# Cross-attention on one core: bias units 2048 columns wide, scores in two PSUM banks, a quarter of 15 units added by TensorE

## The edit

A unit is now 2048 columns wide: 32 a step instead of 64, in two buffers instead of four of half the width. The bias sum takes four PSUM banks and the scores two, so each half of the scores is written into the same two banks, and VectorE's half-maxima alternate with its two adds of a slot. In slots 0 to 14 TensorE adds the last 512 columns of the odd unit, and VectorE the other 1536; the even units and the last one are VectorE's whole. The portions of the mix are 32 a step of the same size, starting seven half slots after the pair's first slot begins. ScalarE makes the exponentials at the end of its slot, behind both units; the small results are taken out of PSUM in the slot after; GpSimd's lower part is made in two halves with a semaphore each; 15 diagonals of weights stand in place of 6. In the last step the second half of the scores uses two of the bias sum's banks.

```diff
-UNITS = 2 * K
-BY_TENSOR = tuple(4 * j for j in range(NH) if j % 4)
-NDIAG = len(BY_TENSOR) // 2
+UNITS = K
+PAIRS = NH // 2
+BY_TENSOR = tuple(2 * j + 1 for j in range(NH - 1))
+QUARTERS = len(BY_TENSOR)
+REST = T - 512
+MIX_LAG = 7
...
-    unit = sbuf(mem, "unit", [128, 4, T // 2])
+    unit = sbuf(mem, "unit", [128, 2, T])
...
-    diag = sbuf(mem, "diag", [128, NDIAG, 128])
-    ps_s = psum(mem, "ps_s", [128, T])
-    ps_g = psum(mem, "ps_g", [128, T // 2])
+    diag = sbuf(mem, "diag", [128, QUARTERS, 128])
+    ps_s = psum(mem, "ps_s", [128, T // 2])
+    ps_g = psum(mem, "ps_g", [128, T])
...
+        def lower_of(kind, s, j):
             pool.wait_ge(upper_part, at(s, NH, j + 1))
             if kind != FIRST or j >= 2:
                 pool.wait_ge(lower_turned[j % 2], at(s, 8 * NH, 16 * (j // 2)))
-            pool.tensor_tensor(part[:, j % 2, 1, :], probs[:, j % 2, :], part[:, j % 2, 0, :],
-                               ALU.subtract).then_inc(lower_part, 1)
+            for lo, done in ((0, lower_first), (T // 2, lower_part)):
+                hi = lo + T // 2
+                pool.tensor_tensor(part[:, j % 2, 1, lo:hi], probs[:, j % 2, lo:hi], part[:, j % 2, 0, lo:hi],
+                                   ALU.subtract).then_inc(done, 1)
...
-        def scores(kind, s, j):
-            if j == 12:
+        def scores(kind, s, j, h):
+            if h == 0 and j == 12:
                 pe.wait_ge(small_out_v, small_count(kind, s, 0, "v"))
-            elif j % 4 == 0 and kind != FIRST:
-                pe.wait_ge(small_out_v, small_count(FIRST if s == 1 else MID, s - 1, j + 4, "v"))
+            elif h == 0 and j % 4 == 0 and kind != FIRST:
+                pe.wait_ge(small_out_v, small_count(kind_of(s - 1), s - 1, j + 4, "v"))
             bcol = (s % B) * T
-            for h in range(2):
-                if not (kind == FIRST and j == 0):
-                    pe.wait_ge(taken, at(s, 2 * NH, 2 * j - 1 + h))
-                for q_part, c_part, c in ((0, 0, 0), (0, 1, 0), (0, 0, 1), (0, 1, 1), (1, 0, 0), (1, 0, 1)):
-                    lo = (2 * h + c) * 512
-                    mm = pe.matmul(ps_s[:, lo:lo + 512], q_t[:, q_part, j, :],
-                                   ctx_t[:, c_part, bcol + lo:bcol + lo + 512],
-                                   start=(q_part, c_part) == (0, 0), stop=q_part == 1)
-                mm.then_inc(scored, 1)
...
+            if kind == LAST and h == 1:
+                pe.wait_ge(bias_added, at(s, UNITS, 0))
+                dst = ps_g
+            else:
+                dst = ps_s
+            if kind == LAST and j:
+                pe.wait_ge(taken, at(s, 2 * NH, 2 * j - 1 + h))
+            elif not (kind == FIRST and j == 0 and h == 0) and not (kind == LAST and h):
+                pe.wait_ge(taken, at(s, 2 * NH, 2 * j + h))
+            for q_part, c_part, c in ((0, 0, 0), (0, 1, 0), (0, 0, 1), (0, 1, 1), (1, 0, 0), (1, 0, 1)):
+                lo = (2 * h + c) * 512
+                mm = pe.matmul(dst[:, c * 512:(c + 1) * 512], q_t[:, q_part, j, :],
+                               ctx_t[:, c_part, bcol + lo:bcol + lo + 512],
+                               start=(q_part, c_part) == (0, 0), stop=q_part == 1)
+            mm.then_inc(scored, 1)
...
+        def mix(kind, s, t):
+            n, q = (32 * s + t - MIX_LAG) // 4, (32 * s + t - MIX_LAG) % 4
+            if n < 0 or n >= PAIRS * STEPS:
+                return
+            of, pair = n // PAIRS, n % PAIRS
+            if q == 0:
+                for odd in range(2):
+                    pe.wait_ge(upper_turned[odd], at(of, 8 * NH, 16 * (pair + 1)))
+                    pe.wait_ge(lower_turned[odd], at(of, 8 * NH, 16 * (pair + 1)))
+                if n:
+                    pe.wait_ge(mix_out, n)
+                if of and pair == 0:
+                    pe.wait_ge(ctx_next, at(of, 16, 0))
+            out = ps_u[:, 0:256]
+            for k in range(4 * q, 4 * q + 4):
                 for c_part, p_part in ((0, 0), (0, 1), (1, 0)):
-                    mm = pe.matmul(ps_u[:, 0:256], ctx_h[:, own, c_part, k, :],
-                                   probs_t[:, par, p_part, k, :, :].rearrange("p h f -> p (h f)"),
+                    mm = pe.matmul(out, ctx_h[:, of % 2, c_part, k, :],
+                                   probs_t[:, pair % 2, p_part, k, :, :].rearrange("p h f -> p (h f)"),
                                    start=k == 0 and (c_part, p_part) == (0, 0), stop=k == NB - 1 and c_part == 1)
-            if i == 3:
+            if q == 3:
                 mm.then_inc(mixing, 1)
...
-        def add_unit(kind, s, m):
-            half, k = m // K, m % K
-            if half == 0 and k == BY_TENSOR[0]:
-                pe.wait_ge(diag_ready, (s + 1) // B + 1)
+        def add_quarter(s, j):
+            if s == 0 or (s + 1) % B == 0:
+                pe.wait_ge(diag_ready, QUARTERS * ((s + 1) // B) + j + 1)
+            m = BY_TENSOR[j]
             pe.wait_ge(unit_ready, at(s, UNITS, m + 1))
             pe.wait_ge(bias_added, at(s, UNITS, m))
-            for lo in (0, 512):
-                mm = pe.matmul(ps_g[:, lo:lo + 512], diag[:, BY_TENSOR.index(k), :], unit[:, m % 4, lo:lo + 512],
-                               start=False, stop=True, skip_group_check=True)
-            mm.then_inc(bias_added, 1)
+            pe.matmul(ps_g[:, REST:T], diag[:, j, :], unit[:, m % 2, REST:T],
+                      start=False, stop=True, skip_group_check=True).then_inc(quarter_added, 1)
...
             for j in slots(kind):
                 if j < NH:
-                    scores(kind, s, j)
-                    if kind != LAST and 4 * j in BY_TENSOR:
-                        add_unit(kind, s, 4 * j)
-                for i in range(4):
-                    if (kind != FIRST or j >= 3) and j <= NH + 2:
-                        mix(kind, s, par, j, i)
-                    if i == 1:
-                        small_product(kind, s, j)
-        for lo in (0, 512):
-            mm = pe.matmul(ps_g[:, lo:lo + 512], ident[:, :], w_value[:, 0:4, :].rearrange("p n d -> p (n d)"),
-                           start=True, stop=True)
+                    scores(kind, s, j, 1)
+                mix(kind, s, 2 * j)
+                if kind != LAST and j < QUARTERS:
+                    add_quarter(s, j)
+                if j < NH - 1:
+                    scores(kind, s, j + 1, 0)
+                elif j == NH - 1 and kind != LAST:
+                    scores(kind_of(s + 1), s + 1, 0, 0)
+                if kind == LAST or j < NH:
+                    mix(kind, s, 2 * j + 1)
+                small_product(kind, s, j)
+        pe.matmul(ps_g[:, REST:T], ident[:, :], w_value[:, 0:4, :].rearrange("p n d -> p (n d)"),
+                  start=True, stop=True).then_inc(opened, 1)
+        scores(FIRST, 0, 0, 0)
...
         def unit_of(kind, s, par, m):
-            if kind != FIRST or m >= 4:
-                act.wait_ge(bias_added, at(s, UNITS, m - 3))
-            half, k = (m // K) % 2, m % K
-            lo = (par if m >= UNITS else 1 - par) * T + half * (T // 2)
+            if kind != FIRST or m >= 2:
+                act.wait_ge(bias_added, at(s, UNITS, m - 1))
+            if 3 <= m < UNITS and m - 2 in BY_TENSOR:
+                act.wait_ge(quarter_added, at(s, QUARTERS, BY_TENSOR.index(m - 2) + 1))
+            lo = (par if m >= UNITS else 1 - par) * T
             to = s + 2 if m >= UNITS else s + 1
-            act.activation(unit[:, m % 4, :], side[:, lo:lo + T // 2], ACT.Relu,
+            k = m % UNITS
+            act.activation(unit[:, m % 2, :], side[:, lo:lo + T], ACT.Relu,
                            scale=gw(to, k), bias=gw(to, K + k)).then_inc(unit_ready, 1)
...
-                for m in range(2):
-                    unit_of(kind, s, par, m)
+                unit_of(kind, s, par, 0)
             for j in slots(kind):
-                more = kind != LAST
                 if more:
-                    for m in (4 * j + 2, 4 * j + 3):
-                        unit_of(kind, s, par, m)
+                    unit_of(kind, s, par, 2 * j + 1)
+                for kind2, s2, j2 in leaving(kind, s, j):
+                    if j2 in QUERY_SLOTS or SMALL[kind2][j2] == "a":
+                        take(kind2, s2, j2)
+                if more and (j < NH - 1 or s + 2 < STEPS):
+                    if j == NH - 1:
+                        act.wait_ge(side_next, at(s, 16, 16))
+                    unit_of(kind, s, par, 2 * j + 2)
+                if j % 2 == 1 and (kind != FIRST or j >= 5) and j <= NH + 3:
+                    act.wait_ge(mixing, at(s, PAIRS, (j - 5) // 2 + 1))
+                    act.activation(mix_t[:, :], ps_u[:, 0:256], ACT.Copy).then_inc(mix_out, 1)
                 if j < NH:
                     act.wait_ge(max_ready, at(s, NH, j + 1))
                     act.activation(probs[:, j % 2, :], probs[:, j % 2, :], ACT.Exp, scale=-1.0,
```

(115 more changed lines are left out.)

94 lines of the change are left out of this document (21 added, 73 removed).

## The computation

```python
def _attention(x, src, dist, bias, Wq, Wk, Wv, Wo, Wth, bth, Wto, bto):
    q = jnp.einsum('bfd,dnh->bfnh', x, Wq) * H ** (-0.5)
    k = jnp.einsum('btd,dnh->btnh', src, Wk)
    v = jnp.einsum('btd,dnh->btnh', src, Wv)
    hbias = jax.nn.relu(dist[..., None] @ Wth + bth)      # 32 units for each (query, context row)
    qs_bias = (hbias @ Wto + bto)[..., 0]
    logits = jnp.einsum('btnh,bfnh->bnft', k, q)
    logits = logits + bias + qs_bias[:, None]
    w = jax.nn.softmax(logits, axis=-1)
    out = jnp.einsum('bnft,btnh->bfnh', w, v)
    return jnp.einsum('bfnh,nhd->bfd', out, Wo)
for i in range(L):                                        # L = 4, B = 4: 16 steps
    x = x + _attention(_norm(x), ...)
    x = x + jax.nn.relu(_norm(x) @ Wf1[i] + bf1[i]) @ Wf2[i] + bf2[i]
```

## The kernel as it stood

| | |
|---|---|
| Median of 3 runs | 2289.59 us |
| The profiled execution's own time / its span | 2292.3 us / 2290.3 us |
| TensorE matmul busy | 2064.8 us (90%) |
| VectorE busy | 1948.9 us (85%) |
| ScalarE busy | 1905.2 us (83%) |
| GpSimd busy | 1730.6 us (76%) |
| Mean granted TensorE clock | 0.96 |

### Its profile

One profiled execution on the slowest core, in us unless ns is written; L12 is line 12 of the kernel. 1 busy time (PEld: TensorE's weight loads), 2 busy tenths in 40 slices (PEclk: granted clock), 3 DMA queues, 4 the chain that ended last, 5 costly groups with the idle time before them and its releaser, 6 DMA issues. The chain is left out here.

```text
span 2290.3 us, 34951 instructions
## 1 busy us (share of the span) xinstructions
PE 2064.8 (90%) x12577; PEld 1372.9 (60%) x12577; DVE 1948.9 (85%) x3211; ACT 1905.2 (83%) x2201; POOL 1730.6 (76%) x733
## 2 busy tenths in 40 slices
PE   3769999999999999999999999999999999987689
PEld 3745656665656566565656565656565565655576
DVE  6989998999999999999999999999999999842541
ACT  5879989999989999999999899999999999732253
POOL 3438978888888888898888888888888888887200
PEclk8679999999999999999999999999999999998779
DMA  6748888888888988888888988888888878787300
GB/s 217 251 114 177 169 168 143 169 157 189 160 174 172 169 169 161 170 175 175 157 178 154 184 154 169 157 174 176 176 171 165 175 134 156 143 144 136 83 1 5
DMA packets 1100895, 359.05 MB, mean 157 GB/s; under 512 B 1075310, under 2 KB 1087284, under 8 KB 1092404
## 3 DMA queue, kind: packets, MB, share of 16 engines
q1 hardware_dynamic: 1096316, 356.61, 77.1%
q10 hardware_dynamic: 4408, 0.22, 0.1%
HBM read 75.47 MB, written 12.85 MB: 39 GB/s over the span
## 5 line engine op out<-in xcount | busy, mean ns | idle before, releaser
L469 ACT ACTIVATE unit<-side,gw_all 128x1024 f32<-128x1024 f32 x960 | 1135.0, 1234 | 4.2 <-PEq L683 3.0
L269 POOL TENSOR_TENSOR part<-probs,part 128x2048 f16<-128x2048 f32 x256 | 1047.1, 4090 | 20.5
L568 DVE SCALAR_TENSOR_TENSOR ps_g<-unit,gw_all,ps_g 128x1024 f32<-128x1024 f32 x720 | 925.7, 1286 | 63.0 <-PE ps_g L386 16.7
L372 PE MATMUL ps_u<-probs_t,ctx_h 128*128 128x256 f16 x6144 | 763.1, 275 | 34.3 <-DMA probs_t<-part 34.2
L372 PEld LDWEIGHTS ps_u<-probs_t,ctx_h 128*128 128x128 f16 x6144 | 604.1, 99 | 232.9 <-issue 147.3
L347 PE MATMUL ps_s<-ctx_t,q_t 128*128 128x512 f16 x3072 | 705.5, 379 | 0.0
L499 ACT ACTIVATE probs<-probs,negmax 128x2048 f32<-128x2048 f32 x256 | 512.5, 2002 | 206.3 <-DVE negmax L618 206.3
L265 POOL CAST part<-probs 128x2048 f16<-128x2048 f32 x256 | 484.2, 1891 | 259.0 <-ACT probs L499 258.9
L615 DVE CUSTOM_DVE_ANT_0 probs<-ps_s,bias 128x1024 f32<-128x1024 f32 x512 | 609.6, 1221 | 15.3 <-PE ps_s L347 9.5
L347 PEld LDWEIGHTS ps_s<-ctx_t,q_t 128*128 128x128 f16 x3072 | 300.9, 98 | 311.2 <-issue 3.7
L386 PE MATMUL ps_g<-unit,diag 128*128 128x512 f32 x720 | 356.4, 618 | 97.9 <-DVE ps_g L568 50.6
(11 more groups left out here) (196 smaller groups left out, 1329.7 us busy)
## 6 DMA issues: line engine op xcount, KB each, us to landing
side<-in_fside_BxSxS SPq DMA_DIRECT2D x16, 1024.0 KB, 7.1
mask<-in_mask_Bx1x1xS_ff SPq DMA_DIRECT2D x16, 1024.0 KB, 6.2
ctx_h<-ctx_parts SPq DMA_DIRECT2D x15, 1024.0 KB, 6.3
probs_t<-part SPq DMA_TRANSPOSE x512, 4.3
ctx_parts<-ctx_h SPq DMA_DIRECT2D x4, 1024.0 KB, 6.7
score_weights<-w_score SPq DMA_DIRECT2D x4, 1024.0 KB, 4.5
value_weights<-w_value SPq DMA_DIRECT2D x4, 1024.0 KB, 4.8
w<-in_L_ffn_w SPq DMA_DIRECT2D x16, 256.0 KB
```

The source lines that it names most:

```text
L269: pool.tensor_tensor(part[:, j % 2, 1, :], probs[:, j % 2, :], part[:, j % 2, 0, :], ALU.subtract).then_inc(lower_part, 1)
L372: mm = pe.matmul(ps_u[:, 0:256], ctx_h[:, own, c_part, k, :], probs_t[:, par, p_part, k, :, :].rearrange("p h f -> p (h f)"), start=k == 0 ...
L469: act.activation(unit[:, m % 4, :], side[:, lo:lo + T // 2], ACT.Relu, scale=gw(to, k), bias=gw(to, K + k)).then_inc(unit_ready, 1)
L568: dve.scalar_tensor_tensor(out=bias[:, 1 - par, lo:hi] if k == K - 1 else ps_g[:, :], in0=unit[:, m % 4, :], scalar=gw(s + 1, 2 * K + k), ...
```

## Timing with the edit

The kernel now needs 4.1% less time.

The changed kernel takes 2199.03 us (median of 4 runs, 2192.2 to 2199.89) against 2291.24 us before on the same chip: ratio 0.9589, 95% interval 0.9562 to 0.9616. That is 92 us less. TensorE's mean granted clock over 400-1600 us is 0.99 in both kernels, so the clock is not the cause.

What follows compares the result with a forecast made beforehand. VectorE was to become the bound: 114.5 us a step plus some 4 us of waits give 118.5, which is 4.6 less in each of 15 steps, about 70 us, so 2220 us, range 2165 to 2295.

Steps and rivals of the forecast that it cites:

- VectorE keeps its load: VectorE's work in each step: fewer, wider adds total 68.0 us against 66.9, so it stays at 114.5 us and becomes the bound.
- the 4 us: Waits in each step, some 4 us on top of VectorE's 114.5 us, giving 118.5 us.
- the reason that was given: In each step, work leaves TensorE (116.4 to about 107 us) and ScalarE (113.8 to about 102), leaving VectorE the bound.
- The forecast's sum: VectorE's 114.5 us plus some 4 us of waits: 118.5 us a step, 4.6 less in each of 15 steps.
- TensorE was to fall by 9.1 us a step: TensorE's bias sum: 15 pieces of 512 columns in place of 24, at 1.01 us each; 116.4 becomes about 107 us.
- ScalarE was to fall by 11.8: ScalarE's units in a step: 32 of 2.10 us in place of 64 of 1.234; 113.8 falls to about 102 us.
- The first add of a step, with the mask: VectorE's first wide add of a step, which includes the mask: about 2.97 us against about 2.36 for the others.
- The strongest case against: VectorE and TensorE hand over four times a slot; 0.5 us more waiting a slot gives 2341 us; slower by over 0.5%: 0.14.
- the last step: The last step and the part behind it were to stay nearly as they are.

## Afterwards

### Why the time came out where it was forecast, and the reasons only in part

**The main cause.** The 92 us came from two things that gain more together than apart: a new order, in which VectorE's adds no longer stand waiting one behind the other, and lighter loads of TensorE and ScalarE. The loads are the nine pieces of 512 columns a step that TensorE no longer adds and ScalarE's units in half as many instructions; the order is all the rest: VectorE's wide adds set between its half-maxima (a half-maximum adds the bias to one half of a head's scores and takes its maximum), scores in two banks, the mix, the exponentials and the small results later, GpSimd's lower part in halves. With the lighter loads alone, in the old order, the kernel took 2275.6 us (0.9923 of the kernel before); with the new order alone, under the old loads, put back as nine spare matmuls a pair of heads and units made in two instructions, 2245.7 us (0.9796); with both 2199.0 us (0.9589). Together they gain 4.1%, and one by one 2.0 and 0.8%. The reading that fits is that two paths of nearly the same length held the old kernel, VectorE's own and the one through TensorE and ScalarE, so that each change alone ran into the other path. The account of VectorE, in us a step (busy and idle shares of the 400-1600 us window times the step):

| | step | busy | idle before adds | idle before half-maxima | other idle |
|---|---|---|---|---|---|
| old order, old loads | 122.9 | 114.5 | 4.1 | 3.1 | 1.1 |
| old order, light loads | 121.5 | 113.9 | 3.1 | 3.4 | 1.1 |
| new order, old loads | 120.6 | 114.5 | 0.0 | 5.2 | 0.9 |
| new order, light loads (the change) | 117.1 | 113.6 | 0.0 | 2.6 | 0.9 |

The order takes out the idle time in front of the adds; the loads take out the wait for scores, and only once the order is new. Of the 5.8 us that a step became shorter, 4.1 stood in front of the adds. The parts of the order were not taken out one by one, but for VectorE's freedom from waiting: with waits put back there alone the kernel took 2361 us, more than all of the gain.

**Right: VectorE keeps its load and is what bounds the changed kernel, about 118.5 us a step.** The forecast was 2220 us, 70 us less than before; measured were 2199 and 92. A step took 117.1 us, with VectorE busy 113.6 (114.5 forecast) and idle 3.5 (4 forecast); waits of 0.167 us put in front of 64 of its instructions a step lengthened the step by 10.7 us, to 2361 us. It bounds it barely: with 8.0 us a step of its adds left out the kernel took 2174 us, 25 us less, and VectorE waited for scores instead. That the idle time came out near the 4 us is in part luck: no row stood behind the 4 us, and with the lighter loads alone, the reason that was given, 7.6 us of idle time a step stayed. The forecast's sum also dropped a term: it had VectorE's adds go from 66.9 to 68.0 us and left the load at 114.5. Measured they are 68.1 and 68.2, as the two old adds with the mask took 1.92 us each and not 1.286.

**Wrong: that the lighter loads of TensorE and ScalarE are by themselves what frees VectorE.** The forecast had TensorE set the pace, so VectorE's 8.6 us of idle time a step were waiting on the others, and their relief would shrink it to 4. But 4.1 us stood in front of VectorE's own adds, 1.1 of it for TensorE's turn and 3.0 with no other engine named: the kernel makes each add wait for the one before it, and three adds in a row took 4.08 us, 0.22 more than 3 x 1.286. The lighter loads alone brought the 4.1 to 3.1 and no further; the new order brought it to nothing, by setting adds and half-maxima alternately. In the new order the loads are worth 47 us, which is what is lost when they are put back. The adds are also fewer, 32 in place of 52 a step, which was not run apart: at the mean of 31.0 us over 475 adds, 20 fewer are some 1.3 us of the 3.1, an estimate. The price of such waits was run: making each add and half-maximum of the changed kernel wait for the instruction before it, and nothing else, cost 162 us. The page "VectorE: DVE Perf Modes" of the Trainium skill, section "The DRAIN you can't avoid", says of a chain of copies that a semaphore after each "costs nothing extra here"; in this kernel, with adds and half-maxima in place of copies, 64 waits a step cost 10.7 us, and the measurement decides. The page "Perfetto Trace Analysis" of the Trainium skill, section "Optimizing Scalar/DVE Operations", says that the write-acknowledgement part of an instruction overlaps with the next one; this trace agrees as far as the overlap goes, a half-maximum starting 0.09 us before the add ahead of it has ended.

**Sizes that were off.** TensorE was to fall by 9.1 us a step and fell by 6.6 (116.0 to 109.4): a piece of 512 columns costs about what was forecast, 1.03 us for 1.01, but the halves of the scores now run apart at 1.47 us in place of 1.38, 32 x 0.09 = 2.9 us a step given back. ScalarE was to fall by 11.8 and fell by 9.0 (113.6 to 104.6): the mean of 1.234 us counts an overlap twice, since two units of 1024 columns in a row took 2.36 us together and not 2.47. In the new order, putting back TensorE's old load alone costs 31 us (2230.4), ScalarE's alone 17 (2215.7). The first add of a step, with the mask, took 3.37 us in the mean, not 2.97.

**The strongest case against did not come about: that strict turns between TensorE and VectorE cost 0.5 us more a slot.** Turns there are: TensorE stands 38.4 us of 1200 for VectorE to read a half. But VectorE's wait in front of the half-maxima fell from 30.7 to 26.5 us of 1200, as a half of the scores, 1.47 us, is made while an add of 1.8 or 2.35 us runs (in one slot from 1003.42 us, under the add of 1003.28 to 1005.63).

**Missed: the last step.** It was to stay as it was and became 6.3 us shorter (103.2 to 96.9 us between its first and last exponential). It was 96.7 with the new order under the old loads and 103.7 with the old order under light loads, so the order does it; which part of it is open.

**Left open.** What the turns on one bias sum cost in the old order, and what the later mix is worth by itself: the runs made for them moved another wait with them. The old kernel with spare matmuls in the mix in place of TensorE's adds took 2393 us, with TensorE standing 85.7 us of 1200 for transposed probabilities; the changed kernel with the mix half a slot earlier took 2586 us, with TensorE standing 172.5 us of 1200 for ScalarE's copy of the mix. The spare matmuls that put TensorE's old load back also stand behind the wait of the mix (19.1 us of 1200), so the split between order and loads holds for that placement.

### What to carry to other kernels

Before idle time of a nearly full engine is put down to the others, look at what stands in front of it: a gap before each of its own dependent instructions is its own path, and alternating them with independent work can remove it, as it did here. When two engines are within a few per cent of full, a relief of one can show little by itself, so each has to be priced with the other already relieved. A stand-in or a shifted stage tests its theory only if it stays on the same side of every wait of its engine.

### What the runs showed that was not expected

A wait of VectorE on its own last result costs 0.167 us a piece here, and the idle time of the profile shows only part of it: of the 0.66 us that four such waits add to a slot (1200/150 = 8.00 us in place of 1200/163.5 = 7.34), 0.43 are idle time (98.0/150 in place of 35.8/163.5) and 0.23 are busy time that no longer overlaps (1102.0/150 in place of 1164.2/163.5). The add with both inputs in SBUF (unit and mask) took 2.35 us in the first step and 3.37 in the mean of ten later ones, with the same columns; the cause was not tried. GpSimd's subtraction in two halves takes 2 x 2.19 us in place of 4.09, 0.29 us more a slot; VectorE, which waits for its result, shows no idle time on it in the changed kernel's 400-1600 us.
